# Layer norms of finished batches done inside two attention layers and the query-softmax layer

**Profile.** One profiled execution on the slowest core, in us unless ns is written; L12 is line 12 of the kernel. 1 busy time (PEld: TensorE's weight loads), 2 busy tenths in 40 slices (PEclk: granted clock), 3 DMA queues, 4 the chain that ended last, 5 costly groups with the idle time before them and its releaser, 6 DMA issues. The chain is left out here.

```text
span 1779.1 us, 21766 instructions
## 1 busy us (share of the span) xinstructions
PE 1593.6 (90%) x7500; PEld 694.5 (39%) x7500; DVE 1034.6 (58%) x2172; ACT 931.4 (52%) x1574; POOL 396.3 (22%) x352
## 2 busy tenths in 40 slices
PE   6899999999989897799999868697899998999998
PEld 3344444344333332244343323693222223444443
DVE  6676773111059899766677567143788854633332
ACT  6766666435568886410466610132377784433333
POOL 4110100001169898300122200431120200100000
PEclk8999999999989999999999989598799998999999
DMA  5111210200000000000211470403211203000000
GB/s 150 55 38 46 64 19 2 91 0 0 5 1 5 5 2 4 32 13 1 48 25 25 159 276 2 30 7 126 74 58 43 65 10 117 1 0 0 0 1 24
DMA packets 51492, 72.33 MB, mean 41 GB/s; under 512 B 11050, under 2 KB 44096, under 8 KB 49622
## 3 DMA queue, kind: packets, MB, share of 16 engines
q1 hardware_dynamic: 50102, 69.21, 12.8%
q0 software_dynamic: 1280, 1.73, 1.2%
HBM read 48.30 MB, written 18.12 MB: 37 GB/s over the span
## 5 line engine op out<-in xcount | busy, mean ns | idle before, releaser
L670 ACT ACTIVATE a_probs_sb<-a_t_ps 128x512 f32<-128x512 f32 x512 | 286.6, 595 | 120.9 <-PE a_t_ps L546 70.5
L761 DVE CUSTOM_DVE_ANT_0 a_biased<-a_s_ps,a_bias 128x512 f32<-128x512 f32 x256 | 166.5, 686 | 66.4 <-issue 66.2
L542 PE MATMUL a_t_ps<-a_stack 126*128 126x512 bf16 (+1 forms) x512 | 165.4, 386 | 22.4 <-ACT a_probs_sb L670 9.3
L768 DVE TENSOR_REDUCE a_least_sb<-a_s_ps 128x2 f32<-128x1024 f32 x128 | 153.3, 1221 | 34.5 <-PE a_s_ps L523 34.2
L523 PE MATMUL a_s_ps<-a_stack 96*128 96x512 bf16 (+1 forms) x512 | 151.5, 400 | 20.7 <-DMA a_stack<-a_stacks 14.3
L1559 POOL TENSOR_TENSOR s_dbu<-s_du,s_bs 128x1024 f32<-128x1024 f32 x64 | 151.8, 2382 | 33.6 <-DVE s_h L1639 27.9
L3033 ACT ACTIVATE c_hid<-c_up_ps,c_b 128x512 f32<-128x512 f32 x128 | 87.7, 687 | 128.8 <-PE c_up_ps L2950 125.6
L1639 DVE TENSOR_TENSOR_SCAN s_h<-s_ps,s_dbu 128x1024 f32<-128x1024 f32 x64 | 146.6, 2290 | 14.0 <-ACT s_ps L1422 8.7
L3164 DVE TENSOR_TENSOR c_hid<-c_hid,c_g_ps 128x2048 f32<-128x2048 f32 x32 | 73.1, 2287 | 126.9 <-PE c_g_ps L2968 126.9
L560 PE MATMUL a_o_ps<-a_probs_sb,a_vpad 128*16 128x512 f32 x1024 | 136.6, 606 | 0.2 <-ACT a_probs_sb L670 0.2
L1172 PE MATMUL s_ps<-s_hc,ident 128*128 128x512 f32 x256 | 122.2, 599 | 1.3 <-DVE s_hc L1648 1.3
(11 more groups left out here) (488 smaller groups left out, 2643.3 us busy)
## 6 DMA issues: line engine op xcount, KB each, us to landing
x_wu<-in_x_wu SPq DMA_DIRECT2D x2, 4096.0 KB, 17.8
a_stacks<-a_p SPq DMA_DIRECT2D x16, 384.0 KB, 2.9
a_stack<-a_stacks SPq DMA_DIRECT2D x32, 192.0 KB, 3.9
a_stack<-a_stacks SPq DMA_DIRECT2D x64, 96.0 KB, 2.4
a_stacks<-a_p SPq DMA_DIRECT2D x16, 256.0 KB, 2.4
q_q<-q_q SPq DMA_DIRECT2D x32, 128.0 KB, 2.3
x_wd<-in_x_wd SPq DMA_DIRECT2D x2, 2048.0 KB, 33.2
a_rope<-in_a_rope SPq DMA_DIRECT2D x2, 1024.0 KB, 5.6
```

The costliest lines, as they stand in the source:

```text
L542: last = nc.tensor.matmul(out, operand(1, k, pair, e, TURNED_ROWS)[:, t * P:(t + 1) * P], operand(0, k, pair, e, TURNED_ROWS), start=True, ...
L670: nc.scalar.activation(probs[:, y % PROB_RING, e, :], bank("turned", y, e), ACT.Exp, scale=-1.0).then_inc(probs_ready, 1)
L761: nc.vector.tensor_tensor_reduce(out=biased[:, e, :], in0=s_ps[:, 2 * (x % 2) + e, :], in1=bias[:, h, at:at + N], scale=1.0, scalar=3.0e38 ...
L768: nc.vector.tensor_reduce(least[:, k % 2, both], s_ps[:, 2 * (x % 2):2 * (x % 2) + 2, :], axis=AX.X, op=ALU.min).then_inc(least_ready, 1)
```

**Timings so far.**

- kernel, median of 3: 1781.65 us (1780.71 to 1782.47)
- the profiled execution: 1780.95 us, its span 1779.1 us
- granted TensorE clock, mean: 0.955
- TensorE (PE) busy: 1593.6 us, 90%
- VectorE (DVE) busy: 1034.6 us, 58%
- ScalarE (ACT) busy: 931.4 us, 52%
- GpSimd (POOL) busy: 396.3 us, 22%
- chain that ended last: under 1% listed by line, the final norm

**Task.**

```python
def _layernorm(x, axis=-1, eps=1e-05):
    m = jnp.mean(x, axis=axis, keepdims=True)
    v = jnp.var(x, axis=axis, keepdims=True)
    return (x - m) / jnp.sqrt(v + eps)
...
    x = _layernorm(x + _L0_attn_ref(...), axis=-1)   # 16 heads of 8, ALiBi
    x = _layernorm(x + _L0_ffn_ref(...), axis=-1)    # gated MLP
    x = _layernorm(x + _L1_attn_ref(...), axis=-1)   # selective scan
    x = _layernorm(x + _L1_ffn_ref(...), axis=-1)    # mixture of experts
    x = _layernorm(x + _L2_attn_ref(...), axis=-1)   # query softmax
    x = _layernorm(x + _L2_ffn_ref(...), axis=-1)    # sparse experts
    x = _layernorm(x + _L3_attn_ref(...), axis=-1)   # 16 heads of 8
    x = _layernorm(x + _L3_ffn_ref(...), axis=-1)    # expert choice
```

**Change tried.** Four norm stages norm one batch each in place of four: the last batch ahead of the gated MLP, the sparse experts and the expert choice, and the first batch ahead of the last attention. The other batches are normed inside the attention loops and the query-softmax loop. There TensorE takes the mean with `avg`, VectorE subtracts it, GpSimd squares, TensorE takes the variance, ScalarE makes Ln and Exp, and GpSimd (in the query softmax VectorE) multiplies into `xT`; the two intermediates of an attention use `prod` and a new `rstd`, each with two buffers. In both attentions batches 0 to 2 go to the last batch's steps 5, 7, 13, 15 and 29 and to step 5 of the drain; in the query softmax to slots 0 to 11 of the last batch. The last attention also norms its own batches 1 to 3 before its first step, after batch 0's products are split and while the stacks load. The filler matmuls there go from 6 to 2, and in the first attention from 7 to 10.

```diff
         core.nc.tensor.matmul(out, core.nothing[:, 0:rows], core.ones_row[:, 0:size], start=True, stop=True)
...
     centred_ready, square_ready, var_ready, logvar_ready, rstd_ready = core.norm_flags
-    done = core.norms * B
-    core.norms += 1
+    done = core.norms
+    core.norms += len(batches)
+    todo = list(enumerate(batches))
...
-            for i in range(B):
+            for n, i in todo:
                 nc.tensor.matmul(centred[:, cols(i)], core.centre[:, :], xT[:, cols(i)],
                                  start=True, stop=True).then_inc(centred_ready, 1)
-                if i > 0:
-                    variance(i - 1)
-            variance(B - 1)
+                if n > 0:
+                    variance(*todo[n - 1])
+            variance(*todo[-1])
             if busy:
-                pe.wait_ge(logvar_ready, done + 1)
-                keep_busy(core, pe, var[:, 0:N], 2)
+                unused = [i for i in range(B) if i not in batches]
+                if not unused:
+                    pe.wait_ge(logvar_ready, done + 1)
+                keep_busy(core, pe, var[:, cols((unused or batches)[0])], 2)
...
+NEXT_NORM_AT = {(B - 1, 5): (0, 0), (B - 1, 7): (1, 0), (B - 1, 13): (0, 1), (B - 1, 15): (1, 1),
+                (B - 1, 29): (2, 0), (B, 5): (2, 1)}
...
+            layernorm_stage(core, xT, f"{tag}_ln", prefetch=load_weights, batches=[0])
         attend(core, A, xT, tag, M, alibi, (load_weights, load_out_weights) if first else None)
...
+        b, part = NEXT_NORM_AT[i, s]
+        return len(own) + b, b, part
+    own_norms = [(b - 1 - part, b - part, part) for b in range(1, B + 1) for part in range(2) if b - part in own]
     TOTAL = ATT_STEPS + BATCH_STEPS
-    uses = [("between", -1, VALUES_AT)]
+    uses = [("between", -1, VALUES_AT)] + [("own", b, part) for _, b, part in own_norms]
     for x in range(TOTAL):
         if 0 <= x - LAG < ATT_STEPS:
...
@@ -485,7 +512,12 @@
                 if n < 0:
                     return
                 kind, i, s = uses[n]
-                if kind == "turned":
+                if kind == "own":
+                    wait(pe, logvar_ready if s else centred_ready, i)
+                elif kind == "between" and (i, s) in NEXT_NORM_AT:
+                    m, _, part = norm_of(i, s)
+                    wait(pe, logvar_ready if part else centred_ready, m + 1)
+                elif kind == "turned":
                     wait(pe, probs_ready, 2 * i + s + 1)
                 elif turns(s):
                     wait(pe, turned_kept, group_at(i, s) + 1)
...
                                             probs[:, y % PROB_RING, h % 2, :], start=(t == 0), stop=(t == KT - 1))
                 last.then_inc(sums_ready, 1)
+            def norm(m, b, part, out):
+                if part == 0:
+                    nc.tensor.matmul(out, core.avg[:, :], xT[:, cols(b)], start=True, stop=True).then_inc(mean_ready, 1)
+                else:
+                    wait(pe, square_ready, m + 1)
+                    nc.tensor.matmul(out, core.avg[:, :], prod[:, 1, m % 2, :], start=True,
+                                     stop=True).then_inc(var_ready, 1)
             def make_between(i, s):
+                if (i, s) in NEXT_NORM_AT:
+                    m, b, part = norm_of(i, s)
+                    free_bank("between", i, s)
+                    wait(pe, added, b + 1)
...
+                    return
                 if s == VALUES_AT:
+                    wait(pe, normed, min(i + 1, len(own)))
                     project_values(i + 1)
                     return
...
                 if s in PRODUCTS_AT:
                     if alibi:
                         wait(pe, core.more_x_loaded, 16)
+                    wait(pe, normed, min(i + 1, len(own)))
...
@@ -602,7 +650,10 @@
                                  start=True, stop=True).then_inc(products_ps, 1)
             project_values(0)
             wait(pe, sums_cleared, 1)
-            keep_busy(core, pe, o_ps[:, :], 7 if alibi else 6)
+            for m, b, part in own_norms:
+                free_bank("own", b, part)
+                norm(m, b, part, bank("own", b, part))
+            keep_busy(core, pe, o_ps[:, :], 10 if alibi else 2)
             for x in range(TOTAL):
...
                 wait(act, sums_ready, KT * (k + 1))
                 nc.scalar.activation(values[:, k % 2, :], o_ps[:, :], ACT.Copy).then_inc(values_kept, 1)
+            def norm(m, src):
+                wait(act, var_ready, m + 1)
+                wait(act, normed, m - 1)
+                nc.scalar.activation(rstd[:, m % 2, :], src, ACT.Ln, bias=core.eps[:, 0:1]).then_inc(logvar_ready, 1)
+                wait(act, logvar_ready, m + 1)
+                nc.scalar.activation(rstd[:, m % 2, :], rstd[:, m % 2, :], ACT.Exp, scale=-0.5).then_inc(rstd_ready, 1)
...
             keep_v(0)
             copy_middle(0)
+            for m, b, part in own_norms:
+                if part == 1:
+                    norm(m, bank("own", b, part))
             if alibi:
...
                     keep_least(group_at(*before), bank("between", *before))
+                if before in NEXT_NORM_AT and norm_of(*before)[2] == 1:
+                    norm(norm_of(*before)[0], bank("between", *before))
                 if 0 <= y < ATT_STEPS:
...
                 wait(dve, products, 4 * i + 4)
                 nc.vector.tensor_tensor(prod[:, :, 0, :], prod[:, :, 0, :], prod[:, :, 1, :],
                                         ALU.add).then_inc(rotated, 1)
+            def centre(m, b, src):
+                wait(dve, mean_ready, m + 1)
+                wait(dve, normed, m - 1)
+                wait(dve, low, B if m >= len(own) else 1)
+                nc.vector.tensor_tensor(prod[:, 0, m % 2, :], xT[:, cols(b)], src, ALU.subtract) \
+                    .then_inc(centred_ready, 1)
...
             nc.vector.tensor_tensor(parts[:, :, 2, :], prod[:, :, 0, :], parts[:, :, 1, :],
                                     ALU.subtract).then_inc(low, 1)
+            for m, b, part in own_norms:
+                if part == 0:
+                    centre(m, b, bank("own", b, part))
             if alibi:
...
+                if (i, s) in NEXT_NORM_AT:
+                    m, b, part = norm_of(i, s)
+                    if part == 0:
+                        centre(m, b, bank("between", i, s))
+                    continue
                 if s in PRODUCTS_AT:
...
                                         ALU.subtract).then_inc(low, 1)
+            def square(m):
+                wait(pool, centred_ready, m + 1)
+                wait(pool, var_ready, m - 1)
+                nc.gpsimd.tensor_tensor(prod[:, 1, m % 2, :], prod[:, 0, m % 2, :], prod[:, 0, m % 2, :],
+                                        ALU.mult).then_inc(square_ready, 1)
+            def finish(m, b):
+                wait(pool, rstd_ready, m + 1)
+                nc.gpsimd.tensor_tensor(xT[:, cols(b)], prod[:, 0, m % 2, :], rstd[:, m % 2, :],
+                                        ALU.mult).then_inc(normed, 1)
             if alibi:
...
+            for m, b, part in own_norms:
+                if part == 0:
+                    square(m)
+                else:
+                    finish(m, b)
             for x in range(TOTAL):
                 i, s = divmod(x, BATCH_STEPS)
+                if (i, s) in NEXT_NORM_AT:
+                    m, b, part = norm_of(i, s)
+                    if part == 0:
+                        square(m)
+                    else:
+                        finish(m, b)
                 if turns(s) and s in between(i):
...
-        layernorm_stage(core, xT, "f0_ln", prefetch=load_weights)
+        layernorm_stage(core, xT, "f0_ln", prefetch=load_weights, batches=[B - 1])
         ps = core.ps(mem, "s_ps", [P, 8, N])
...
+        def coming(g):
+            i, s = divmod(g, Q_SLOTS)
+            if i + 1 < B:
+                return [(i + 1, s)]
+            b, part = divmod(s, 4)
+            return [(B + b, part)] if b + 1 < B else []
...
-                    wait(pe, v_kept, j)
-                    nc.tensor.matmul(p_ps[:, :], core.avg[:, :], xT[:, cols(j)], start=True,
+                    wait(pe, v_kept, min(j, B))
+                    if j >= B:
+                        wait(pe, logvar_ready, j)
+                        wait(pe, added, 2 * (j - B + 1))
+                    nc.tensor.matmul(p_ps[:, :], core.avg[:, :], xT[:, cols(j % B)], start=True,
                                      stop=True).then_inc(mean_ready, 1)
                 if s == 2:
                     wait(pe, square_ready, j + 1)
...
                     outputs(g // Q_PAIRS - 2)
-                if g // Q_SLOTS + 1 < B:
-                    prepare(g // Q_SLOTS + 1, g % Q_SLOTS)
+                for j, s in coming(g):
+                    prepare(j, s)
             outputs(Q_HEADS - 2)
...
-                    nc.vector.tensor_tensor(centred[:, :], xT[:, cols(j)], p_ps[:, :],
```

(95 more changed lines are left out.)

**Effect.** The kernel now needs 0.76% more time.

The changed kernel is slower: 1794.36 us (median of 26 runs, 1787.73 to 1807.31) against 1782.19 us for the kernel before, a ratio of 1.0076 with a 95% interval of 1.0059 to 1.0094. The profiled execution took 1794.16 us, its span 1792.3 us.

The account below looks back on a forecast made before the run. The prediction took TensorE as the limit in the last batches. Its terms, 20.5 - 12.5 - 3.5 + 2 = 6.5 us saved, gave 1775 us, between 1767 and 1782, with 0.66 for faster by over 0.2%.

Parts of the forecast that it names:

- four short norm stages: Whole-width norm stages doing one batch instead of four: 19 us from earlier ends plus 1.5 us from less queueing, 20.5 us saved.
- inserted matmuls: Last batches of both attentions and query softmax: moved norm matmuls paid nearly in full on TensorE, 12.5 us cost.
- late first scores: Start of last attention: the three own norms' chain holds first scores back to about 1250.5, 3.5 us later.
- warmer clock: After the gap, in both attentions: a warmer clock should return about 2 us.
- 4.7 us for the three norms in the query softmax: Last batch of query attention: inserted norms, two fp32 matmuls per batch at 0.86 us each, put at 4.7 us.
- The price in the attentions: Last batches: insertions cost 4.3 us in the first attention, 3.5 us in the last, where idle time absorbs some.
- The strongest way to the other side: Inserted steps take a ring bank and ScalarE time, 18 at 1.3 us, not 0.7; own norms 6 us; about 1787 us.

**Why the prediction was wrong.**

The forecast was 1775 us, 6.5 us faster, from four terms: four short norm stages give 20.5 us, inserted matmuls cost 12.5 us in the last batches, the late first scores of the last attention cost 3.5 us, and a warmer clock returns 2 us. The kernel became 12.2 us slower (1794.36 for 1782.19 us). The main cause is the query softmax: alone, its part of the change makes the kernel slower by a ratio of 1.0087 (1793.65 for 1780.97 us), and its loop grew from 162.6 to 175.2 us, for 1.8 us gained in the norm stage behind it. With that part undone the kernel took 1784.94 us for 1780.97 us.

Between the two traces the kernel grew by 13.2 us, 19.7 us from the forecast. Two terms miss by 7.9 us each, the query softmax and what the norm stages give; the first attention misses by 0.8 us one way, the last attention as a whole by 0.8 us the other way (with the 2 us of clock counted there), and 3.9 us lie in stages that the change doesn't touch.

**The step that failed first: 4.7 us for the three norms in the query softmax.** They cost 12.6 us. The forecast priced six matmuls at 0.86 us, the distance of two starts in a norm stage. In this loop it is 1.05 us from the start of an inserted matmul to that of the next work, 6.3 us for the six. The larger part was left out: the matmuls form a chain through three other engines inside four slots of the loop, one after the other. GpSimd's order puts a scaling of v ahead of the square, and that scaling needs a reciprocal from VectorE; so the square is ready late, and TensorE, which has reached the variance matmul, waits 1.5 to 1.8 us for it in each of the three batches, 4.8 us in all:

```profile
979.57 1.12 PE L2082 MATMUL q_p_ps<-q_sq,avg 128*128 128x512 f32 x2 [1.51 <-POOL q_sq L2180]
```

The scores that follow it in TensorE's order start only behind it, at 980.62, and VectorE's wait for scores in the last batch went from 6.5 to 15.1 us. The Trainium skill says, in "TensorE: Matmul & The Clock Gate", section "Step-by-step: what each phase is for", that only weight loads are pulled ahead and that matmuls stay in program order; by that rule a blocked matmul holds up every matmul behind it, and this trace agrees.

With each norm spread over five slots in place of four, so that the variance matmul and the product come one slot later, and nothing else changed, that wait was gone and the loop grew by 7.5 us instead of 12.6 us (1789.74 us in all, 8.8 us above the kernel before, where the whole change lies 12.2 us above it). Of the 7.5 us, 6.9 us are busy time of TensorE. Of the 5.1 us that the later slot saved in the traces, 3.4 us go with the wait alone: with the same loop and wait but without the fillers of the short norm stages, the clock in the last batch stayed at 1.00 and the loop took 173.5 us, 3.4 us more than with the later variance. The other 1.7 us go with a stretch at half clock right behind the second wait (1.93 us for a matmul of 1.12 us). Two of three traces with that wait have the stretch; that the wait caused it is not shown. No run put the square ahead of the scaling. From the start of the loop to the last batch, 127 us, it is the same in both kernels.

**The norm stages gave 12.6 us and not 20.5 us.** The size came from the step between the first and the fourth product (4.8 us), as if the product ended the stage. In the short stages something else does. Ahead of the sparse experts SyncE needs 8.0 us to issue its loads, from 1018.32 to 1026.33, and the product is ready at 1023.52: 1.8 us are gained. Ahead of the gated MLP four filler passes at half clock end 1.2 us after the product. Without the fillers that stage ended no sooner (8.5 us for 8.4 us): in that trace two of its loads took 1.6 us more of SyncE, and the queue ended 1.2 us after the product in its turn. The four stages gained 3.0, 1.8, 4.0 and 3.8 us.

**The price in the attentions was low, by less.** The first was put at 4.3 us and grew by 5.1 us in the pair of traces, and by 4.9 to 7.4 us in four more with the same norms in it; in two traces where that attention was unchanged it was also 0.8 and 1.2 us longer than before. So each of these moves paid 4 us or more on a full TensorE for 3 to 4 us gained, which is no trade. The two attentions' last-batch norms alone came out slower by a ratio of 1.0036 (1.0001 to 1.0070). The three fillers added in the first attention were not tested alone.

**The start of the last attention was put at 3.5 us later for 2 us of clock.** (The forecast's own time for the first scores, 1250.5, is 3.1 us behind the row at 1247.39, and not 3.5 us.) They came 5.1 us later, and by the loop's step 9 the clock had returned 6.4 us: 32.9 us from the start, 34.2 us before. But the gain didn't last. With only the norms ahead of the first step in, the granted clock fell to 0.82 in the next 38 us, where it had been 0.95, and the time was 1781.83 us for 1782.82 us, ratio 0.9985 (0.9956 to 1.0013). The norm stage's 4.0 us went into an attention 4.1 us longer. The changed kernel has the same drop, 0.81 in the 36 us behind step 9.

**The strongest way to the other side** was named as every inserted step costing 1.3 us in the loops and the last attention's own norms 6 us, 1787 us in all; with the forecast's other terms that adds up to 1788.5 us. The loss was larger still, and concentrated in the one loop where the chain met a tight order on another engine.

Left open: 3.9 us of the 13.2 us between the two traces lie in stages that the change doesn't touch, and the scatter of the sparse experts (below) is larger than that. In the last attention the parts don't add up: the norms ahead of the first step alone made it 4.1 us longer, the last-batch norms alone 5.4 us, both together 4.2 us. Nothing here says why the clock falls where it does.

**What to carry to other kernels.**

Moving matmuls out of a short serial stage into a loop in which TensorE is 92 to 98% busy saves only the stage's latency, and that only down to its next limit: before counting it, look at what ends second there (here the issue of the prefetches, then the fillers). For work put into a software pipeline, walk its chain over all engines' program orders, and ask for each consumer whether its producer stands behind something that waits itself; one slot more between square and variance made the loop 3.4 to 5.1 us shorter here. Price an inserted matmul by the distance of starts in the loop that it goes to (1.05 us), and not in the stage that it comes from (0.86 us). A filler that ends after the real work isn't for that reason useless: without four passes in each short norm stage the last attention began colder and took 255.3 us for 249.1 us, and the kernel 1800.89 us (four runs) for 1794.36 us, though how much of that is the fillers isn't settled.

**What the runs showed of the hardware that was not expected.**

The sparse experts, whose code is the same in all these kernels, took from 97.9 to 116.4 us for one stretch (from the slot transposes to the next norm), and the granted TensorE clock in it goes with the time. Over eight traces it falls from 0.83 at 97.9 us to 0.69 at 116.4 us, in step but for one trace, that of the changed kernel. The kernel with the query-softmax part alone, and the one with the attentions' last-batch norms alone:

```profile
1130.10:1228.00 97.90, 80.33 (x552) 73.44 (x552) 31.43 (x118) 19.82 (x68) 34.02 (x36) 0.83 0.24 38
```

```profile
1122.50:1238.90 116.40, 98.52 (x552) 91.59 (x553) 31.95 (x118) 19.91 (x69) 34.13 (x36) 0.69 0.21 32
```

The kernel before had 102.3 us at 0.79, the changed one 102.9 us at 0.81. No run here shows what sets the clock in that stage. A total that moves by 18 us in one stage is why stretches of the traces, and not totals alone, decide here.

In the last batch of the query softmax GpSimd's scaling of v took 1.34 us where VectorE's product of `q_xc` and `q_rs` had begun just before it (983.02, 995.15 and 1005.11 in the changed kernel), and 1.04 us otherwise:

```profile
995.15 0.66 DVE L2222 TENSOR_TENSOR xT<-q_xc,q_rs 128x512 f32<-128x512 f32 x1
995.37 1.34 POOL L2187 TENSOR_TENSOR q_vs<-q_v,q_inv 128x512 f32<-128x512 f32 x1 [5.38 <-DVE q_inv L2229]
...
999.55 1.04 POOL L2187 TENSOR_TENSOR q_vs<-q_v,q_inv 128x512 f32<-128x512 f32 x1 [2.84 <-issue]
```

The Trainium skill's page "SBUF — State Buffer", section "SBUF: two separate sides", says that VectorE with two SBUF inputs and GpSimd lock each other out of a shared port pair. The three slowed cases are of that kind, and the trace agrees with it. With the norms spread over five slots the product met no scaling twice (985.84 and 1007.28) and took 0.68 us, and once the scaling was first (995.80): then the scaling took 1.04 us and the product 1.17 us. So it was the later of the two that lost time.
